# Attention's sum over i by identity products on TensorE, and a router that takes its six experts from the logits

**Trace summary.** One profiled execution on the slowest core, in us unless ns is written; L12 is line 12 of the kernel. 1 busy time (PEld: TensorE's weight loads), 2 busy tenths in 40 slices (PEclk: granted clock), 3 DMA queues, 4 the chain that ended last, 5 costly groups with the idle time before them and its releaser, 6 DMA issues.

```text
span 453.3 us, 6725 instructions
## 1 busy us (share of the span) xinstructions
PE 347.7 (77%) x1792; PEld 264.5 (58%) x1792; DVE 273.7 (60%) x889; ACT 126.1 (28%) x345; POOL 304.9 (67%) x380
## 2 busy tenths in 40 slices
PE   1878687586666379973999999999999999999100
PEld 0767586475565255532786776787666677876100
DVE  5999989989999986992333433343323234433144
ACT  2143012122222326761232333323223323233000
POOL 7599698887387113575577777777777878887510
PEclk9989989889969868996999999999999999999755
DMA  8999910000000000001599999998999987555579
GB/s 281 391 386 362 355 60 12 12 16 13 27 12 14 13 25 14 27 25 49 140 234 238 259 256 251 252 241 226 254 231 251 242 235 168 81 87 72 72 212 341
DMA packets 42324, 72.94 MB, mean 161 GB/s; under 512 B 4912, under 2 KB 31024, under 8 KB 42160
## 3 DMA queue, kind: packets, MB, share of 16 engines
q1 hardware_dynamic: 30000, 55.21, 36.4%
q0 software_dynamic: 12288, 17.31, 21.7%
HBM read 55.19 MB, written 17.31 MB: 160 GB/s over the span
## 4 chain that ended last, share of the span: by engine, by line
PE 40%; DVE 19%; DMA 16%; POOL 12%; issue 11%; ACT 1%; SPq 1%; DVEq 0%; POOLq 0%; ACTq 0%
DMA routed_sum<-prod,slot_token 11%; PE bank L1186 11%; POOL kv L381 5%; PE bank L1079 5%; DVE prod L531 5%; PE bank L1097 4%; PE bank L1205 4%; PE bank L1207 4%; DVE o L543 3%; PE bank L1171 2%; DMA qT<-token_rows,slot_token 2%; POOL prod L397 2%; DVE rank_hot L639 2%; PE bank L1007 2%; POOL routed_sum L478 2%
## 5 line engine op out<-in xcount | busy, mean ns | idle before, releaser
L478 POOL DMA_INDIRECT routed_sum<-prod,slot_token x64 | 101.4, 1585 | 36.8 <-issue 11.2
L1186 PE MATMUL bank<-w_sb,xn 128*128 128x352 f32 x256 | 87.9, 467 | 0.3 <-ACT xn L948 0.3
L465 POOL DMA_INDIRECT qT<-token_rows,slot_token x64 | 67.9, 1060 | 22.9 <-issue 15.8
L381 POOL TENSOR_TENSOR kv<-kT 128x256 f32<-128x256 f32 (+1 forms) x128 | 61.8, 512 | 11.0 <-PE bank L1009 11.0
L1007 PE MATMUL bank<-kv,T 128*128 128x192 f32 x128 | 38.5, 385 | 38.7 <-DVE prod L531 22.4
L1186 PEld LDWEIGHTS bank<-w_sb,xn 128*128 128x128 f32 x256 | 49.4, 194 | 28.8 <-issue 13.2
L781 DVE TENSOR_SCALAR prod<-bank,gate 128x256 f32<-128x256 f32 x64 | 30.9, 483 | 56.5 <-PE bank L1207 32.5
L770 DVE TENSOR_TENSOR he<-ge,bank 128x176 f32<-128x176 f32 x64 | 21.6, 337 | 71.4 <-ACT ge L956 71.4
L956 ACT ACTIVATE ge<-bank 128x176 f32<-128x176 f32 x64 | 20.3, 318 | 132.8 <-PE bank L1186 132.8
L531 DVE TENSOR_TENSOR prod<-bank,qT 128x128 f32<-128x128 f32 (+1 forms) x192 | 51.0, 320 | 3.0 <-POOL o L402 1.8
L1079 PE MATMUL bank<-kT,sw_sb 128*128 128x512 f32 (+1 forms) x96 | 49.7, 621 | 0.9 <-ACT prod L878 0.5
(11 more groups left out here) (117 smaller groups left out, 588.8 us busy)
## 6 DMA issues: line engine op xcount, KB each, us to landing
w_sb<-in_wa SPq DMA_DIRECT2D x64, 480.0 KB, 5.1
routed_sum<-blank SPq DMA_DIRECT2D x2, 2176.0 KB, 19.5
wb_sb<-in_wb SPq DMA_DIRECT2D x64, 48.0 KB, 5.0
token_rows<-rows SPq DMA_DIRECT2D x16, 136.0 KB, 1.7
T<-in_taps SPq DMA_DIRECT2D x4, 512.0 KB, 7.1
T<-routed_sum SPq DMA_DIRECT2D x4, 512.0 KB, 5.4
kT<-routed_sum SPq DMA_DIRECT2D x4, 512.0 KB, 5.6
out<-kT SPq DMA_DIRECT2D x4, 512.0 KB, 4.2
```

Of the source, the lines that this page charges most:

```text
L381: last = pool.tensor_tensor(kv[:, h % KVR, :, part].rearrange("p a (i j) -> p a i j", i=HH2), ki.unsqueeze(3).to_broadcast([P, LB * GB, HH ...
L465: pool.indirect_dma_start(out=xe[:, s, :], out_offset=None, in_=xf_dram, in_offset=bass.IndirectOffsetOnAxis(ap=slot_token[:, e:e + 1], ax ...
L478: pool.indirect_dma_start(out=acc_dram[i], out_offset=bass.IndirectOffsetOnAxis(ap=slot_token[:, e:e + 1], axis=0), in_=ye[:, j % YE_R, :] ...
L1186: last = pe.matmul(HH[j % 2][:, 0:2 * FI], lhsT=xeT[:, j % 2, k, :], rhs=w_sb[:, r, k * 2 * FI:(k + 1) * 2 * FI], start=k == 0, stop=k == 1)
```

**Starting point.**

- time, median of 3: 452.68 us (452.54 to 453.35)
- the profiled execution: time, span: 455.02 us, 453.3 us
- PE busy: 347.7 us (77%)
- DVE busy: 273.7 us (60%)
- POOL busy: 304.9 us (67%)
- ACT busy: 126.1 us (28%)
- DMA: 72.94 MB

**Task.**

```python
def xattn(k, v, q, ssm_kernel, D, head_dim):       # k = v = ctx (16, 128, 256), q = layernorm(x)
    k_, v_, q_ = [a.reshape(B, H, head_dim, L) for a in (k, v, q)]          # H 16, head_dim 8, L 256
    kv = jnp.einsum('bhil,bhjl->bijhl', k_, v_)
    y = jnp.fft.irfft(jnp.fft.rfft(kv, n=2 * L) * jnp.fft.rfft(ssm_kernel, n=2 * L), n=2 * L)[..., :L]
    out = y + kv * D[None, None, None, :, None]
    out = jnp.einsum('bijhl,bhil->bjhl', out, q_)                           # the sum over i
    return jnp.transpose(out, (0, 2, 1, 3)).reshape(B, H * head_dim, L)

def ffn(x, gate_w, w1, w2, w3, sw1, sw2, sw3):     # x = layernorm(x), 2048 tokens of 256
    scores = jax.nn.softmax(xf @ gate_w.T, axis=-1)                         # 64 experts
    gate_vals, idx = jax.lax.top_k(scores, 6)
    # each expert takes its tokens in order of token number, at most 128; the slot table holds token numbers
    h = jax.nn.silu(jnp.einsum('ecd,eid->eci', xe, w1)) * jnp.einsum('ecd,eid->eci', xe, w3)
    ye = jnp.einsum('eci,edi->ecd', h, w2)
    # routed: each token's six rows of ye, times its gates, added
    z = jax.nn.silu(xf @ sw1.T) * (xf @ sw3.T) @ sw2.T
    return routed + z

x = x + xattn(ctx, ctx, layernorm(x), ssm_kernel, D, 8)
x = x + ffn(layernorm(x), gate_w, w1, w2, w3, sw1, sw2, sw3)
```

**Patch.** The sum over i has one step on GpSimd for every head: the upper four products of i are added to the lower four, into a buffer S of [8, 4, 128] per partition that lies in ring places of the expert weights. TensorE finishes the sum and the transposition in one: for each half tile four products of S with the identity are accumulated in PSUM, 32 for a group, in two batches of two tiles. Nine of the first sixteen experts' weights are loaded only after the last group's sum, two of them after each tile of the tail. `o` and VectorE's `sum_i` are gone.

The router takes the largest eight and their indices from the logits, writes the indices without a cast, computes the gates from six exponentials, and uses float16 one-hots; rank one-hot and token one-hot get two buffers. The token number is one value (up to 2,048) where it was lane and tile number, so that the table has 64 columns. Counting (`stage_count`) is split from the table's products, which run one tile later.

```diff
-BF16 = mybir.dt.bfloat16
+F16 = mybir.dt.float16
...
+FIRST_LOADS = 7
...
+        S = [w_sb[:, :, :].rearrange("p r c -> p (r c)")[:, FIRST_LOADS * WA + i * LB * GB * I4 * P:FIRST_LOADS * WA + (i + 1) * LB * GB * I4 * P
+                                                         ].rearrange("p (a i c) -> p a i c", i=I4, c=P) for i in range(2)]
...
+            for e in range(FIRST_LOADS):
+                load_weights(*divmod(e, BLK))
+            e = FIRST_LOADS
+            for t in range(B):
+                j = t % GB
+                sp.wait_ge(xf_ready, t + 1)
+                sp.wait_ge(index_done, t + 1)
+                sp.wait_ge(gates_out, t + 1)
+                sp.dma_start(xf_dram[t * P:(t + 1) * P, :], rows[:, j, :]).then_inc(stored[j], 16)
+                if t > LEFT:
+                    sp.wait_ge(o_sum, B)
+                    for _ in range(2):
+                        if e < 2 * BLK:
+                            load_weights(*divmod(e, BLK))
+                            e += 1
...
 # GpSimd
-                if n < 0 or n >= GROUPS * H or not pool_sums(n):
+                if n < 0 or n >= GROUPS * H:
                     return
-                h, k = n % H, sums(n, True)
+                g, h = divmod(n, H)
                 pool.wait_ge(y_used, n + 1)
-                if n >= H:
-                    pool.wait_ge(o_tr, 2 * (n // H))
...
+                if h == 0 and g >= 2:
+                    pool.wait_ge(o_sum, GB * (g - 1))
+                pr = prod[:, n % PR, :, :].rearrange("p a (i j) -> p a i j", j=HD)
+                pool.tensor_tensor(S[g % 2][:, :, :, h * HD:(h + 1) * HD], pr[:, :, 0:I4, :], pr[:, :, I4:HD, :], ALU.add
+                                   ).then_inc(pairs_done, 1)
...
 # VectorE
-            def sum_i(g, h):
-                n = H * g + h
...
+            def x2(g, tiles):
+                for j in tiles:
                     t = GB * g + j
-                    dve.wait_ge(o_tr, 2 * g + j // 2 + 1)
-                    tr = ATT[g][j // 2]
...
+                    dve.wait_ge(o_sum, t + 1)
+                    dve.tensor_tensor(X[:, t, :], X[:, t, :], ATT[g][j % 2][:, 0:L], ALU.add).then_inc(x2_done, 1)
...
             def largest(t, j):
                 dve.wait_ge(logit_done, t + 1)
-                if later(t):
-                    dve.wait_ge(negm_ready, t)
+                if later(t, 2):
+                    dve.wait_ge(ex_ready, t - 1)
                 dve.sem_inc(held, 1)
-                dve.max(top[:, :], LOGIT).then_inc(top_done, 1)
-            def negative(t, j):
+                dve.max(top[:, t % 2, :], LOGIT).then_inc(top_done, 1)
+            def best_experts(t, j):
                 dve.wait_ge(top_done, t + 1)
-                if later(t):
-                    dve.wait_ge(ex_ready, t)
...
+                if later(t, GB):
+                    dve.wait_ge(onehot_ready, t - GB + 1)
+                dve.sem_inc(held, 1)
+                dve.max_index(rows[:, j, EXP:EXP + 8].bitcast(U32), top[:, t % 2, :], LOGIT).then_inc(index_done, 1)
+            def gates_of(t, j):
                 dve.wait_ge(ex_ready, t + 1)
-                dve.reciprocal(rsum[:, :], exsum[:, :]).then_inc(router_step, 1)
-            def scores(t, j):
...
+                dve.reciprocal(rsum[:, :], exsum[:, t % 2, :]).then_inc(rsum_ready, 1)
+                dve.wait_ge(rsum_ready, t + 1)
+                dve.tensor_scalar(rows[:, j, GATE:GATE + TOPK], ex6[:, t % 2, :], rsum[:, 0:1], None, ALU.mult
+                                  ).then_inc(gates_out, 1)
             def choose(t, j):
-                dve.wait_ge(router_step, t * R_STEPS + 6)
+                dve.wait_ge(index_done, t + 1)
                 if later(t, 2):
-                    dve.wait_ge(table_done, t - 1)
+                    dve.wait_ge(counted, t - 1)
+                    dve.wait_ge(hot_ready, t - 1)
                 dve.tensor_tensor(onehot[:, t % 2, :, :], iota_e[:, :].unsqueeze(1).to_broadcast([P, TOPK, E]),
-                                  rows[:, j, EXP:EXP + TOPK].unsqueeze(2).to_broadcast([P, TOPK, E]),
+                                  rows[:, j, EXP:EXP + TOPK].bitcast(U32).unsqueeze(2).to_broadcast([P, TOPK, E]),
                                   ALU.is_equal).then_inc(onehot_ready, 1)
             def rank_of_choice(t, j):
                 dve.wait_ge(rank_used, t + 1)
                 if later(t):
                     dve.wait_ge(rank_hot_ready, t)
-                dve.tensor_reduce(rank6[:, :], rank[:, :, :], AX.X, ALU.add).then_inc(rank6_ready, 1)
+                with nc.allow_low_precision(reason="one term of the sum is not zero, an integer below 2048"):
+                    dve.tensor_reduce(rank6[:, :], rank[:, :, :], AX.X, ALU.add).then_inc(rank6_ready, 1)
             def rank_onehot(t, j):
                 dve.wait_ge(rank6_ready, t + 1)
-                if later(t):
-                    dve.wait_ge(table_done, t)
...
+                if later(t, 2):
+                    dve.wait_ge(table_done, t - 1)
+                dve.tensor_tensor(rank_hot[:, t % 2, :, :], iota_rk[:, :, :],
+                                  rank6[:, :].unsqueeze(1).to_broadcast([P, CAP, TOPK]), ALU.is_equal
                                   ).then_inc(rank_hot_ready, 1)
...
-            STEPS = ((3, 1, largest), (7, 1, rank_of_choice), (3, 2, negative),
-                     (5, 0, one_over), (5, 1, scores), (5, 2, best), (6, 0, best_experts), (6, 1, experts_out),
-                     (6, 2, choose), (8, 0, ranks), (8, 2, rank_onehot),)
+            STEPS = ((3, 1, largest), (3, 2, best_experts), (4, 0, choose), (4, 1, gates_of), (5, 1, rank_of_choice),
+                     (6, 0, ranks), (6, 1, rank_onehot),)
...
             dve.wait_ge(table_done, B)
-            dve.tensor_scalar(tabf[:, :], TABLE[:, E:2 * E], float(P), None, ALU.mult).then_inc(table_step, 1)
+            dve.tensor_scalar(empty[:, :], TABLE, 0.0, spare[:, 0:1], ALU.is_equal, ALU.mult).then_inc(table_step, 1)
             dve.wait_ge(table_step, 1)
-            dve.tensor_tensor(tabf[:, :], tabf[:, :], TABLE[:, 0:E], ALU.add).then_inc(table_step, 1)
+            dve.scalar_tensor_tensor(slot_token[:, :], TABLE, -1.0, empty[:, :], ALU.add, ALU.add
+                                     ).then_inc(table_step, 1)
             dve.wait_ge(table_step, 2)
-            dve.tensor_scalar(empty[:, :], tabf[:, :], 0.0, spare[:, 0:1], ALU.is_equal, ALU.mult
-                              ).then_inc(table_step, 1)
...
 # ScalarE
             def softmax(t):
+                act.wait_ge(index_done, t + 1)
+                act.activation(negm[:, :], top[:, t % 2, 0:1], ACT.Copy, scale=-1.0).then_inc(negm_ready, 1)
                 act.wait_ge(negm_ready, t + 1)
-                if later(t):
-                    act.wait_ge(router_step, R_STEPS * (t - 1) + 2)
...
+                if later(t, 2):
+                    act.wait_ge(gates_out, t - 1)
+                act.activation(ex[:, :], LOGIT, ACT.Exp, bias=negm[:, 0:1], scale=1.0, accum_out=exsum[:, t % 2, :])
+                act.activation(ex6[:, t % 2, :], top[:, t % 2, 0:TOPK], ACT.Exp, bias=negm[:, 0:1], scale=1.0
+                               ).then_inc(ex_ready, 1)
...
             def hot(t):
                 act.wait_ge(onehot_ready, t + 1)
-                if later(t):
-                    act.wait_ge(table_done, t)
...
+                if later(t, 2):
+                    act.wait_ge(table_done, t - 1)
+                act.activation(token_hot[:, t % 2, :, :], onehot[:, t % 2, :, :], ACT.Identity, scale=token1[:, t:t + 1]
+                               ).then_inc(hot_ready, 1)
...
 # TensorE
-            def transpose_o(g):
-                pe.wait_ge(red_done, sums(H * g + H, False))
...
+            def sum_o(g, j):
+                t = GB * g + j
+                if j == 0:
+                    pe.wait_ge(pairs_done, H * g + H)
+                    if g == GROUPS - 1:
+                        pe.wait_ge(y_used, H * GROUPS)
+                if t >= 2 and (g < GROUPS - 1 or j >= 2):
+                    pe.wait_ge(x2_done, t - 1)
+                for lb in range(LB):
+                    for i in range(I4):
+                        last = pe.matmul(ATT[g][j % 2][:, lb * P:(lb + 1) * P], lhsT=S[g % 2][:, lb * GB + j, i, :],
+                                         rhs=ident[:, :], start=i == 0, stop=i == I4 - 1)
+                last.then_inc(o_sum, 1)
...
             def stage_table(t, j):
+                pe.wait_ge(hot_ready, t + 1)
+                pe.wait_ge(rank_hot_ready, t + 1)
+                for k in range(TOPK):
+                    last = pe.matmul(TABLE, lhsT=rank_hot[:, t % 2, :, k], rhs=token_hot[:, t % 2, k, :],
+                                     start=False, stop=k == TOPK - 1, skip_group_check=True)
+                last.then_inc(table_done, 1)
+            def stage_count(t, j):
                 pe.wait_ge(rank_used, t + 1)
                 for k in range(TOPK):
```

(94 more changed lines are left out.)

95 lines of the change are left out of this document (14 added, 81 removed).

**Predicted.** VectorE was taken to bound attention, with GpSimd taking its place, and TensorE to become the tail's floor and bound the experts. Sum: 452.7 - 10 - 1 + 4 - 4 = 441.7 us; predicted 441.5 us, range 431 to 452.

**After the run.** Run time went down by 3.1%.

| | before | after |
|---|---|---|
| time, median | 453.01 us (452.54 to 456.33, 4 runs) | 439.03 us (438.18 to 441.54, 4 runs) |
| ratio | | 0.9685, 95% interval 0.962 to 0.975 |
| the profiled execution: time, span | 455.02 us, 453.3 us | 438.18 us, 436.4 us |
| PE, DVE, POOL, ACT busy | 347.7, 273.7, 304.9, 126.1 us | 362.1, 222.5, 311.3, 124.3 us |

The change makes the kernel about 14 us faster.

What follows compares the result with a forecast made beforehand.

Steps and rivals of the forecast that it cites:

- The tail's term (minus 4): Between last head and experts: with fewer router steps TensorE becomes the floor; of some 40 us about a tenth goes.
- The step that the late weight loads cost nothing there: Weight loads moved from the start fall into a stretch with DMA share 0.09, so they cost nothing.
- The last group's products (plus 4): Ahead of the tail: 32 products add 8 us, half hidden behind router steps of the tiles before, so plus 4.
- The groups' term (minus 11): Attention: VectorE loses the reduction and small router operations; groups with router work gain 10 us, the first two 1 us.
- within the attention this fits beside the other TensorE work, barely: Attention groups: 32 products in place of 8 transposes, 8 us a group, fit beside TensorE's other work.
- GpSimd's pace: Attention: GpSimd replaces VectorE as bound, with two products and one 1.025 us addition, 2.07 us a head against 2.58.
- The price of one product (0.25 us forecast): TensorE's sum over i: a 128-column product takes about 0.21 us, with weights to load perhaps 0.25 us.
- The named way to a slower kernel: TensorE at half speed around idle times: products some 14 us a group, conv behind, attention longer, about 459 us; slower 0.12.
- The experts: The expert stage, bound by TensorE, stays as it is.

**Why the total was right and two of its terms were not.**

The prediction gave 441.5 us (its terms add up to 441.7): the groups with router work 10 us shorter and the first two 1 us, 4 us more ahead of the tail for the last group's products, 4 us less in the tail, and the experts unchanged. The measured 439.03 us lies within its range of 431 to 452 us. That the sum came so close is luck in part, as its errors cancel. Between the two traces, which lie 17 us apart, the attention is 6.0 us shorter (11 forecast), the tail with the last group's products 6.5 us (0 forecast), the experts 3.8 us (0 forecast). In what follows the attention half is the new sum over i with the nine late weight loads, and the router half is everything else.

**The main cause** is the router half, in the tail between the last head and the first expert product. Alone it made the kernel 11.8 us faster (441.12 against 452.87 us), and its tail took 46.9 us in the trace against 58.4. The attention half added to it gives only 2.1 us more (439.03 us), which is less than single executions differ. Before, VectorE was the fullest engine of the tail, busy 28.1 of 30 us, and the chain of waits went from TensorE to VectorE and back once a tile, with TensorE waiting for the one-hot of the ranks: 6.16 us a tile as a mean of six. After, the chain runs on TensorE alone, 4.78 us a tile, and VectorE is busy 18.9 of 27 us. VectorE's operations on a tile, compared one by one in the tails of before and of the router half alone, fell by about 2.1 us: the cast of the indices (mean 0.95 us), the copy of the gates (0.56), the second search for the largest eight (0.22) and the sign change (0.15) are gone, the one-hot of the choice fell from 0.84 to 0.55 and that of the ranks from 0.95 to 0.84, and only the operation for the gates is dearer than the old scores (0.46 against 0.25).

Two parts of that are not separated. With the two copies alone taken out, the kernel before got 3 to 4 us faster, its tail 3.0 us shorter. Whether the rest is VectorE's time as such, or the later place of the table's products and the second buffers, which let TensorE run on without VectorE, was not tried.

**The tail's term (minus 4) was right in mechanism and mis-sized.** It took TensorE's 8.08 of 10 us as the floor, and then counted half of the gap. The floor was reached in full: from the first product of the shared layer to the table's last products, seven tiles, the chain takes 30.1 us (163.53 to 193.64) where it took 38.5 us (166.93 to 205.44), 8.4 us less. The way from the last head to that first product is 2.7 us longer, the way from the table to the experts 0.8 us shorter; together the 6.5 us. The step that the late weight loads cost nothing there held: with the router half alone, and all sixteen loads early, the same stretch takes 30.1 us too (162.91 to 192.99).

**The last group's products (plus 4) came out close:** with the router half in the kernel, the attention half lengthens the tail by 5.0 us (46.9 to 51.9). The 32 products took 9.96 us where 8 were forecast, so about half of them was hidden, as assumed. With three of the four products left out the tail was 7.3 us shorter.

**The groups' term (minus 11) failed in the step "within the attention this fits beside the other TensorE work, barely".** Groups 3 and 4 are 5.7 and 5.3 us shorter, as forecast in size, but group 2 is 5.0 us longer, where 1 us less was forecast for groups 1 and 2. The 32 products come in two batches, of 5.47 and 3.57 us in group 2 and of 3.84 and 3.63 us in group 3, and all of them stand on the chain of waits, with conv between them; GpSimd, whose ring holds four heads of pairs, waited for conv 15.8 us in groups 2 to 4. With three of four products left out the kernel took 420.63 us, 18.4 less, with groups 2 to 4 shorter by 5.3, 2.7 and 3.9 us. That it is the length of a batch that costs is not shown: with the products spread over four batches of half the size the kernel took 440.57 to 447.54 us, no faster, and at the start of group 3 the four batches stood on the chain with 7.5 us together as the two had. A second step was mis-sized the other way. GpSimd's pace was forecast at 2.07 us a head and is 0.93 + 0.69 = 1.62 us in the chain of waits. The forecast took the mean of the addition in the router's groups, 1.025 us, for its price; in the whole kernel before its median is 0.731 us and its shortest 0.712, and after it is 0.722 us. 16 heads at 1.62 us are 26 us, and the batches bring the group to 33 to 35. The price of one product (0.25 us forecast) was right at full clock, 0.23 to 0.24 us, and too low where the clock was down (0.34 us in the first batch of group 2, 0.31 us as the mean of the last group).

**The named way to a slower kernel** (TensorE at half speed around its idle times, some 14 us of products a group) came in small part. In groups 3 and 4 the granted clock was 1.00, the upper of its two levels (2.4 GHz), against 0.91 and 0.92 before. But in the first batch of group 2 it was 0.63 to 0.74, and in the last group's products 0.50 at first, after stretches in which TensorE had waited. The attention half does make the kernel slower if it is made alone, by 12 us (464.61 against 452.87 us), by another way: group 2 then takes 41.0 us, with one VectorE operation of 0.25 us standing for 6.55 us on the chain.

**The experts** were forecast unchanged. They are 3.8 us shorter in the trace. In four kernels with the attention half they take 206.4 to 208.3 us (both halves, with one product for four, that half alone, and that half with the scores on ScalarE), against 209.6 to 210.7 in three without it (before, the router half alone, and before without the two copies). But the kernel with the spread batches has that half too, and took 211.1 us in its trace. VectorE's waits for the additions into the routed sums go the same way: 6.7 to 13.9 us in those four, 16.3 to 32.7 us in the three without, and 30.8 us with the spread batches. So the attention half can't be named as the cause; what shortened the experts stays open, and 3 us are close to how far single executions differ.

**What to carry to other kernels.**

A change with two halves can't be judged by the halves: here one alone is 12 us slower, the other 12 us faster, and both together 14 us faster. What the first costs alone is in good part one wait of 6.5 us of a VectorE operation beside a GpSimd that works without a pause. The second takes several such operations away, though not all: its operation for the gates still took up to 1.12 us where 0.23 us is usual. Before moving work to a less busy engine, look whether it falls where other engines wait for that one: 32 products stood on the path between two groups, in two batches and, in the one trace there is, in four, although TensorE was far from full over the group. A mean of an operation's time can hold waiting: price a step by the shortest or the median, and look at the spread. And in a stage that one engine paces, the gain of relieving it goes down to the next engine's floor, which the trace of before gives (here TensorE's busy time per tile).

**What the runs showed of the hardware.**

A short VectorE operation can wait for much longer than one GpSimd operation. A product of 64 elements with a scalar per partition took 6.55 us where it takes 0.24 to 0.28 us, while GpSimd ran the operations of four heads without a pause, and a copy of 6 elements took 5.95 us once that product had been moved to ScalarE. It happened once in each of these two traces, to one of the sixteen tiles; with both halves the operation for the gates, six products with a scalar, took at most 1.12 us, and why it fares better is not shown. In the tail of the kernel before, copy and cast of 6 elements took up to 1.12 and 1.27 us against 0.15 and 0.17, beside GpSimd operations of 1.3 to 2.0 us. The reduction of 384 elements (0.54 us) and the search for the largest eight (0.22 us) did not grow there. TensorE's granted clock was 0.50 from 80.7 to 87.1 us, right after the 6.47 us in which the long wait had left it without work, and conv's products took 0.64 us in place of 0.33.

The Trainium skill, "SBUF — State Buffer", section "SBUF: two separate sides", says that VectorE and GpSimd share a pair of ports which is an exclusive lock: a GpSimd operation, or a VectorE operation in a two-port mode or with two inputs in SBUF, holds it for the whole instruction, and whichever comes second blocks. The runs agree as far as the tail goes: a copy that began at 192.18 us in the kernel before ended at 193.30, just after the GpSimd operation that had begun before it (192.00 to 193.27 us), and the cast behind it ended at 195.34, after the next one (193.35 to 195.32 us). The 6.55 us go past it: twelve operations of GpSimd began and ended in that time, and VectorE's ended only with the last of them (80.68 against 80.63 us), when GpSimd itself had nothing left to do until VectorE went on.
